# The order of TensorE's jobs in a self-attention step: a plain score unit behind each score unit

## The chip, the cores and the metric

The kernel runs on one core of a Trainium2 chip. The metric is the device time of one execution in microseconds; the median of three runs is given, with the lowest and the highest. Besides these runs there is one profiled execution, from which all durations below are read.

## The reference, cut to what matters

The program is a vision transformer over 64 images (four layers, width 128, eight heads of 16), followed by a cross attention between the two halves of the batch and a mixture of eight experts. The part that the change touches is the self-attention inside the four layers, on 197 tokens an image:

```
y = layernorm(h, ln1_w[i], ln1_b[i])
q, k, v = split(y @ qkv_w[i] + qkv_b[i])             # 8 heads of 16
attn = softmax(einsum('bhnd,bhmd->bhnm', q, k) * scale)
h = h + (einsum('bhnm,bhmd->bhnd', attn, v)) @ proj_w[i] + proj_b[i]
```

## The kernel before

Everything of one layer's attention runs image by image, in a software pipeline. One step (the function `step` in `self_attention`, L702 on TensorE) holds work of several images at once: the exact scores, exponentials and values of image s, the row maxima of image s+1 and s+2, the projections of image s+2, the transposed input of image s+3, and the end of image s-1. A layer has 64 full steps plus some in which the pipeline fills and empties. Each engine has its own hand-written list of what it does in a step, in an order that never varies; the engines meet at semaphores only.

An image's eight heads are worked off in four units of two heads. The jobs of TensorE (PE in the profile) in a step are these; the letters tell which part of the 128x128 array they use:

- score unit (R), L597: exact float32 scores of two heads, keys against shifted queries. A head has 16 features and is stored in 32 rows, so the array is used as row tiles of 32 rows (`tile_position=(lo, 0)`): units 0 and 2 use the row tiles at 0 and 32, units 1 and 3 those at 64 and 96. Four matmuls of 198 columns, 8 in the profile, since each float32 one is carried out twice. ScalarE (ACT) takes the exponential (L1049) from the two banks `score`, and the next score unit waits for it (`exp_ready`).
- plain unit (R), L566: the same scores roughly, in float16, of the image ahead, only to find each row's maximum. Four matmuls of 197 columns, with the same rule for the row tiles. VectorE (DVE) reduces them to the negated maximum (L1282) from the two banks `plain`; the next plain unit waits for that (`max_taken`).
- value quad (C), L638: exponentials times values of four heads, which uses the array as column tiles of 32 columns (`tile_position=(0, HROWS * j)`).
- all others (F) use the whole array: `project` Q and K (L538), `back` E0 (L677), `values` (L549), `turn_heads` (L688), `max_job` M (L581, the transpose of the maxima), `project_out` (L698), `turn_rows` (L525).

Two links matter below. M turns the four units' maxima of image s+1; VectorE's `shift_queries` (L1297) adds them to the queries and signals `a_taken_M`; score unit 0 of the next step waits for it. And VectorE's list holds, in this order: maximum 3, the last part of the statistics, `shift_queries`, maximum 0 of the image two ahead, `end_projected`; so maximum 0 always comes after the shift, and plain unit 1 of the next step waits for maximum 0.

In step n=2 of each layer, `warm_up` (L618) adds five large matmuls ahead of value quad 0.

Of the kernel before, what the change touches and what calls it, by code (L numbers as in the profile page):

```python
# [70 lines left out]
def until(engine, semaphore, base, each, count):  # L71

    if not isinstance(count, int) or count > 0:
        engine.wait_ge(semaphore, base * (BATCH * each) + count)
# [26 lines left out]
def run_steps(engine, step):  # L101

    for n in range(FIRST, LOOP_FROM):
        step(Step(0, n))
    with engine.Fori(0, LOOPS) as i:
        for u in range(SLOTS):
            step(Step(i, LOOP_FROM + u))
    for n in range(LOOP_FROM + LOOPS * SLOTS, LAST):
        step(Step(0, n))
# [76 lines left out]
def fusion_kernel(nc, d, out):  # L186
    with ExitStack() as ctx:
# [282 lines left out]
        def _(pe):  # L470
# [39 lines left out]
            def job_bank(T, name, s, base):  # L510

                before = T.before(name, s)
                if before is not None:
                    until(pe, T.taken[before[0]], base, 1, T.turn(*before))
                return work[T.cross][T.bank[name]], T.image(name, s)
# [12 lines left out]
            def project(T, s, base, name):  # L528

                n = T.image(name, s)  # L530
                if not n.valid:
                    return
                ps, _ = job_bank(T, name, s, base)
                if name in ("Q", "Q0", "K0"):
                    until(pe, T.taken["T"], base, 1, n.n + 1)
                side = 0 if name[0] == "Q" else 2
                for at, g in enumerate([int(name[1])] if T.cross else range(2)):
                    mm = pe.matmul(ps[:, at * T.nq:(at + 1) * T.nq], wqk[:, side + g, :], yT[:, n.u, 0:T.nq],  # L538
                                   start=True, stop=True)
                mm.then_inc(T.done[name], 1)  # L540
# [12 lines left out]
            def plain_unit(T, n, base, w):  # L553

                if not n.valid:
                    return
                if w == 0:
                    until(pe, T.q16_ready, base, 1, n.n + 1)
                    until(pe, T.k16_ready, base, 1, n.n + 1)
                until(pe, T.max_taken, base, T.units, n.n * T.units + w)  # L560
                h0, tiles = T.unit[w]
                for t in tiles:
                    _, rows, _, col = T.tiles[t]
                    for j in range(2):
                        lo = HROWS * ((h0 + j) % 4)
                        mm = pe.matmul(plain2[0:rows, j, (t * T.nq if len(tiles) > 1 else 0):][:, 0:T.nk],  # L566
                                       q16[lo:lo + HROWS, n.u % 2, h0 // 4, col:col + rows],
                                       k16[lo:lo + HROWS, T.kv(n).u, h0 // 4, 0:T.nk],
                                       start=True, stop=True, tile_position=(lo, 0))
                mm.then_inc(T.plain_ready, 1)  # L570

            def max_job(T, s, base, name):

                n = T.image(name, s)
                if not n.valid:
                    return
                ps, _ = job_bank(T, name, s, base)
                until(pe, T.max_taken, base, T.units, n.n * T.units + (6 if name == "M0" else T.units))
                for at, g in enumerate([int(name[1])] if T.cross else range(2)):
                    for t, (_, rows, _, col) in enumerate(T.tiles):  # L580
                        mm = pe.transpose(ps[:, at * T.nq + col:at * T.nq + col + rows], negm[0:rows, n.u % 2, t, g, :],  # L581
                                          ident[0:rows, 0:rows])
                mm.then_inc(T.done[name], 1)

            def score_unit(T, n, base, w):

                if not n.valid:
                    return
                h0, tiles = T.unit[w]
                if w == 0:  # L590
                    until(pe, T.taken["M"], base, 1, n.n + 1)
                until(pe, T.exp_ready, base, T.units, n.n * T.units + w)
                for t in tiles:
                    _, rows, _, col = T.tiles[t]
                    for j in range(2):
                        lo = HROWS * ((h0 + j) % 4)
                        mm = pe.matmul(score2[0:rows, j, (t * T.nq if len(tiles) > 1 else 0):][:, 0:T.nq],  # L597
                                       kf[lo:lo + HROWS, T.kv(n).u, h0 // 4, col:col + rows],
                                       qa[lo:lo + HROWS, n.u % 2, h0 // 4, 0:T.nq],
                                       start=True, stop=True, tile_position=(lo, 0))  # L600
                mm.then_inc(T.score_ready, 1)
# [16 lines left out]
            def warm_up():  # L618

                for _ in range(WARM):  # L620
                    pe.matmul(outp[0][:, 0:4 * P].rearrange("p (r c) -> p r c", r=4), ident[:, :],
                              ident[:, :].unsqueeze(1).to_broadcast([P, 4, P]), start=True, stop=True)

            def value_quad(T, n, base, k):

                if not n.valid:
                    return
                if k == 0:
                    until(pe, T.taken["V"], base, 1, n.n + 1)
                    until(pe, T.out_ready, base, 1, n.n)  # L630
                    if n.k == LOOP_FROM - 1:
                        warm_up()
                until(pe, T.exp_ready, base, T.units, n.n * T.units + (2 * k + 2))
                for t in range(2):
                    rows = T.tiles[t][2]
                    for j in range(4):
                        w = 2 * k + j // 2
                        mm = pe.matmul(outp[0][HROWS * j:HROWS * (j + 1), k * T.nq:(k + 1) * T.nq],  # L638
                                       vaug[0:rows, n.u, t, 4 * k + j, :],
                                       ring[0:rows, w % T.ring, j % 2, t * T.nq:(t + 1) * T.nq],  # L640
                                       start=(t == 0), stop=(t == 1), tile_position=(0, HROWS * j))
                mm.then_inc(T.pv_done, 1)
# [20 lines left out]
            def back(T, s, base, name, tiles):  # L663

                n = T.image(name, s)
                if not n.valid:
                    return
                ps, _ = job_bank(T, name, s, base)
                if name == "E0" and T.cross:
                    for g in range(2):  # L670
                        until(pe, T.taken[f"O{g}"], base, 1, n.n + 1)
                elif name == "E0":
                    until(pe, T.out_ready, base, 1, n.n + 1)
                for k, t in enumerate(tiles):
                    col = T.tiles[t][3]
                    for c in range(2):
                        mm = pe.transpose(ps[0:RT, (2 * k + c) * P:(2 * k + c + 1) * P], oT[:, c, col:col + RT], ident[:, :])  # L677
                mm.then_inc(T.done[name], 1)
# [23 lines left out]
            def self_attention(T, base):  # L702
                wv = wqkv[:, 2 * DIM:3 * DIM]

                def step(s):
                    score_unit(T, s, base, 0)
                    value_quad(T, s.at(-1), base, 1)
                    plain_unit(T, s.at(1), base, 1)
                    project(T, s, base, "Q")
                    score_unit(T, s, base, 1)  # L710
                    project(T, s, base, "K")
                    plain_unit(T, s.at(1), base, 2)
                    back(T, s, base, "E0", (0, 1))
                    score_unit(T, s, base, 2)
                    value_quad(T, s, base, 0)
                    plain_unit(T, s.at(1), base, 3)
                    values(T, s, base, wv)
                    turn_heads(T, s, base)
                    score_unit(T, s, base, 3)
                    max_job(T, s, base, "M")  # L720
                    plain_unit(T, s.at(2), base, 0)
                    project_out(T, s, base)
                    turn_rows(T, s, base)

                run_steps(pe, step)
# [1156 lines left out]
```

## Time and profile before

| | us |
|---|---|
| median of three runs | 7262.65 |
| lowest, highest | 7216.89, 7271.89 |
| profiled execution | 7316.58 |
| its span in the trace | 7314.5 |
| PE busy | 6492.8 (89%) |
| DVE busy | 4852.0 (66%) |
| ACT busy | 3737.1 (51%) |
| POOL (GpSimd) busy | 2793.2 (38%) |

The profiled execution is 54 us above the median. A row of the timeline gives the start of a group of like instructions, then the time to the end of its last one; the matmuls overlap in the array and their ends are modelled, so for PE the distance from one row's start to the next row's start is what a job costs. The mean granted TensorE clock of the whole execution is 0.930 of full speed.

### The profile page before, as it was taken

How to read it: one execution, taken by the hardware profiler on the slowest of the kernel's cores; microseconds unless marked ns; L12 is line 12 of the kernel's file. 1: busy time of each engine (PE TensorE's matmuls, PEld its weight loads, DVE VectorE, ACT ScalarE, POOL GpSimd, SP SyncE). 2: the span in 40 equal slices, each digit the busy share in tenths (PEclk: the TensorE clock that was granted, in tenths of full speed). 3: DMA queues.
4: the chain of work that ended last, by engine and by line, in shares of the span. 5: the costliest groups of instructions: out<-in, count | busy, mean ns of one | idle time of the engine just before them, and what ended most of it. 6: DMA issues, size and time to landing. Idle time of an engine off the chain costs nothing. (4 is left out here: it accounts for less than half of the span.)

```text
span 7314.5 us, 174003 instructions
## 1 busy us (share of the span) xinstructions
PE 6492.8 (89%) x56074; PEld 4619.8 (63%) x56074; DVE 4852.0 (66%) x11472; ACT 3737.1 (51%) x7618; POOL 2793.2 (38%) x3188
## 2 busy tenths in 40 slices
PE   5779999799997999879998379999969999999998
PEld 4656666666666666666666334444457777777777
DVE  2224555645556555655556857777779999999999
ACT  1115555455554555545555235565525555555555
POOL 0002222322222222222222522222237777777777
PEclk8778999989998999989999779999959999999999
DMA  9990000000000000000000000000000000000000
GB/s 145 154 138 1 0 0 2 2 1 0 0 2 2 1 0 0 2 2 0 0 0 1 0 1 0 0 0 0 1 23 5 5 5 5 5 5 5 5 5 6
DMA packets 85206, 96.83 MB, mean 13 GB/s; under 512 B 7090, under 2 KB 80867, under 8 KB 81987
## 3 DMA queue, kind: packets, MB, share of 16 engines
q1 hardware_dynamic: 85059, 94.93, 8.2%
q8 instruction: 85, 1.39, 0.1%
q14 instruction: 62, 0.51, 0.0%
HBM read 85.93 MB, written 8.98 MB: 13 GB/s over the span
## 5 line engine op out<-in xcount | busy, mean ns | idle before, releaser
L1282 DVE TENSOR_REDUCE big<-plain 99x4 f32<-99x788 f32 (+2 forms) x1792 | 1559.7, 870 | 1352.3 <-PE plain L566 1347.8
L1806 POOL TENSOR_TENSOR att<-vaug,att 128x550 f16<-128x550 f32 x768 | 1055.7, 1394 | 278.7 <-DVE att L1637 278.7
L1049 ACT ACTIVATE att<-score 99x792 f32<-99x792 f32 x1024 | 851.3, 831 | 565.1 <-PE score L597 552.0
L597 PE MATMUL score<-big 32*99 32x198 f32 x8192 | 969.6, 355 | 3.0 <-ACT att L1049 2.1
L1692 POOL CAST big<-big 128x396 f16<-128x396 f32 (+1 forms) x320 | 173.7, 543 | 1653.6 <-ACT big L990 1632.7
L1167 ACT ACTIVATE vaug<-plain,vec_f 128x275 f32<-128x275 f32 x1024 | 448.3, 487 | 601.9 <-PE plain L884 356.5
L597 PEld LDWEIGHTS score<-big 32*99 32x99 f32 x8192 | 617.3, 164 | 171.4 <-issue 65.8
L566 PE MATMUL plain<-big 32*99 32x197 f16 (+2 forms) x5632 | 626.1, 278 | 55.3 <-DVE big L1282 48.4
L566 PEld LDWEIGHTS plain<-big 32*99 32x99 f16 (+1 forms) x5632 | 267.4, 120 | 544.0 <-issue 294.1
L1637 DVE CAST att<-vaug 128x550 f16<-128x550 f32 x768 | 471.7, 654 | 6.8 <-ACT vaug L1167 4.7
L1619 DVE TENSOR_TENSOR vaug<-vaug,parts 128x275 f32<-128x275 f32 x512 | 461.9, 902 | 17.6
L638 PE MATMUL outp<-att,vaug 99*32 99x198 f32 (+1 forms) x8192 | 461.1, 343 | 1.3 <-ACT att L1049 1.3
L884 PE MATMUL plain<-hilo,big 128*128 128x275 f16 x3072 | 460.2, 287 | 0.0
L1167 ACT ACTIVATE vaug<-score,vec_f 128x275 f32<-128x275 f32 x1024 | 446.8, 496 | 0.6 <-PE score L884 0.6
L884 PE MATMUL score<-hilo,big 128*128 128x275 f16 x3072 | 446.2, 282 | 0.0
L1726 POOL TENSOR_TENSOR xn<-h,mv 99x256 f32 (+3 forms) x320 | 210.9, 659 | 585.9 <-DVE rs L1257 585.9
L1060 ACT ACTIVATE att<-score 99x1100 f32<-99x1100 f32 (+1 forms) x320 | 347.4, 1086 | 168.3 <-PE score L614 168.2
L897 PE MATMUL outp<-att,big 128*128 128x275 f16 x3072 | 425.9, 290 | 1.4 <-POOL att L1806 1.4
L1702 POOL CAST big<-big 128x396 f16<-128x396 f32 (+1 forms) x320 | 174.9, 546 | 641.0 <-ACT big L1000 641.0
L1736 POOL TENSOR_TENSOR h<-h,row_m 99x256 f32 x256 | 186.8, 731 | 552.5 <-DVE xn L1262 552.5
L1806 POOL TENSOR_TENSOR probs<-vaug,probs 128x550 f16<-128x550 f32 x256 | 346.7, 1371 | 82.0 <-DVE probs L1637 82.0
L897 PEld LDWEIGHTS outp<-att,big 128*128 128x128 f16 x3072 | 306.8, 100 | 74.2 <-POOL att L1806 2.1
(201 smaller groups left out, 12801.0 us busy)
## 6 DMA issues: line engine op xcount, KB each, us to landing
big<-in_x SPq DMA_DIRECT2D x43, 588.0 KB, 13.3
big<-in_x SPq DMA_DIRECT2D x43, 567.0 KB, 16.8
att<-in_x SPq DMA_DIRECT2D x21, 588.0 KB, 13.3
att<-in_x SPq DMA_DIRECT2D x21, 567.0 KB, 16.7
vaug<-in_w SPq DMA_DIRECT2D x16, 256.0 KB, 2.8
out<-h SPq DMA_DIRECT2D x64, 49.5 KB
out<-h SPq DMA_DIRECT2D x64, 49.0 KB
h<-in_txt SPq DMA_DIRECT2D x1, 2464.0 KB
```

What stands on the lines that cost most here:

```text
L566: mm = pe.matmul(plain2[0:rows, j, (t * T.nq if len(tiles) > 1 else 0):][:, 0:T.nk], q16[lo:lo + HROWS, n.u % 2, h0 // 4, col:col + rows], ...
L597: mm = pe.matmul(score2[0:rows, j, (t * T.nq if len(tiles) > 1 else 0):][:, 0:T.nq], kf[lo:lo + HROWS, T.kv(n).u, h0 // 4, col:col + rows] ...
L638: mm = pe.matmul(outp[0][HROWS * j:HROWS * (j + 1), k * T.nq:(k + 1) * T.nq], vaug[0:rows, n.u, t, 4 * k + j, :], ring[0:rows, w % T.ring, ...
L884: mm = pe.matmul(bank[:, 0:NALL], wparts[:, 2 * e, w, c, :], y16[:, u, y, 0:NALL], start=(k == 0), stop=(k == 2))
L897: mm = pe.matmul(outp[e % 2][:, 0:NALL], wparts[:, 2 * e + 1, w, c, :], hid16[e % 4][:, y, c, :], start=(c == 0 and k == 0), stop=(c == 3 ...
L1049: act.activation(ring[0:rows, w % T.ring, :, 0:len(tiles) * T.nq], score2[0:rows, :, 0:len(tiles) * T.nq], ACT.Exp).then_inc(T.exp_ready, 1)
L1060: act.activation(ring4[w][0:rows, :, :], score4[0:rows, :, 0:T.nq], ACT.Exp).then_inc(T.exp_ready, 1)
L1167: act.activation(hid[:, e % 2, c, :], (plain + score)[c][:, 0:NALL], ACT.Gelu, bias=vec_f[:, 2 + 4 * e + c:3 + 4 * e + c], scale=1.0 / (XS ...
L1282: dve.tensor_reduce(cols, src[:, :, :, 0:T.nk], AX.X, ALU.max, negate=True).then_inc(T.max_taken, 1)
L1619: dve.tensor_tensor(acc[:, u, :], acc[:, u, :], part_out, ALU.add).then_inc(e_acc, 1)
L1637: dve.tensor_copy(hid16[e % 4][:, 0, k:k + 2, :], hid[:, e % 2, k:k + 2, :]).then_inc(e_hi, 1)
L1806: pool.tensor_tensor(hid16[e % 4][:, 1, k:k + 2, :], hid[:, e % 2, k:k + 2, :], hid16[e % 4][:, 0, k:k + 2, :], ALU.subtract).then_inc(e_l ...
```

## The change

Only the order of TensorE's list in a self-attention step changes. Each plain unit, which stood behind a value quad, a projection or M, is put directly behind a score unit. The lists of all other engines, all waits and all data stay as they are.

```diff
--- before.py
+++ after.py
@@ -704,21 +704,21 @@
 
                 def step(s):
                     score_unit(T, s, base, 0)
+                    plain_unit(T, s.at(1), base, 1)
                     value_quad(T, s.at(-1), base, 1)
-                    plain_unit(T, s.at(1), base, 1)
                     project(T, s, base, "Q")
                     score_unit(T, s, base, 1)
+                    plain_unit(T, s.at(1), base, 2)
                     project(T, s, base, "K")
-                    plain_unit(T, s.at(1), base, 2)
                     back(T, s, base, "E0", (0, 1))
                     score_unit(T, s, base, 2)
+                    plain_unit(T, s.at(1), base, 3)
                     value_quad(T, s, base, 0)
-                    plain_unit(T, s.at(1), base, 3)
                     values(T, s, base, wv)
                     turn_heads(T, s, base)
                     score_unit(T, s, base, 3)
+                    plain_unit(T, s.at(2), base, 0)
                     max_job(T, s, base, "M")
-                    plain_unit(T, s.at(2), base, 0)
                     project_out(T, s, base)
                     turn_rows(T, s, base)
```

First place: TensorE, end of a steady step, from score unit 3 to project_out (`score<-wproj,onT`). L566 is the plain unit, L581 is M, the L74 rows compute or wait in the engine's sequencer. Before:

```order
L597 MATMUL score<-big 99x198 [waits a_exp_ready]
L597 MATMUL score<-big 99x198 x3
L74 ISA [waits a_taken_E0]
L581 MATMUL score<-ident,big 128x99 [waits a_max_taken]
L581 MATMUL score<-ident,big 128x99 x3
L74 ISA [waits a_k16_ready,a_q16_ready]
L566 MATMUL plain<-big 99x197 [waits a_max_taken]
L566 MATMUL plain<-big 99x197 x3
L698 MATMUL score<-wproj,onT 99x128 [waits a_taken_E1]
L698 MATMUL score<-wproj,onT 99x128
L74 ISA [waits a_taken_V]
```

Now:

```order
L597 MATMUL score<-big 99x198 [waits a_exp_ready]
L597 MATMUL score<-big 99x198 x3
L74 ISA [waits a_k16_ready,a_q16_ready]
L566 MATMUL plain<-big 99x197 [waits a_max_taken]
L566 MATMUL plain<-big 99x197 x3
L74 ISA [waits a_taken_E0]
L581 MATMUL score<-ident,big 128x99 [waits a_max_taken]
L581 MATMUL score<-ident,big 128x99 x3
L698 MATMUL score<-wproj,onT 99x128 [waits a_taken_E1]
L698 MATMUL score<-wproj,onT 99x128
L74 ISA [waits a_taken_V]
```

Plain unit 0 stood between M and project_out and now stands ahead of M; behind M there are only project_out and turn_rows, and then score unit 0, which waits for `a_taken_M`.

Second place: TensorE, start of a steady step, from score unit 0 (L597) to projection Q (L538); L638 is the value quad. Before:

```order
L597 MATMUL score<-big 99x198 [waits a_exp_ready,a_taken_M]
L597 MATMUL score<-big 99x198 x3
L638 MATMUL outp<-att,vaug 32x198 [waits a_exp_ready]
L638 MATMUL outp<-att,vaug 32x198 x7
L74 ISA
L566 MATMUL plain<-big 99x197 [waits a_max_taken]
L566 MATMUL plain<-big 99x197 x3
L538 MATMUL misc<-yT,wqk 128x198 [waits a_taken_T]
```

Now:

```order
L597 MATMUL score<-big 99x198 [waits a_exp_ready,a_taken_M]
L597 MATMUL score<-big 99x198 x3
L74 ISA
L566 MATMUL plain<-big 99x197 [waits a_max_taken]
L566 MATMUL plain<-big 99x197 x3
L638 MATMUL outp<-att,vaug 32x198 [waits a_exp_ready]
L638 MATMUL outp<-att,vaug 32x198 x7
L538 MATMUL misc<-yT,wqk 128x198 [waits a_taken_T]
```

Plain unit 1, which waits for maximum 0 (`a_max_taken`), now stands ahead of the value quad, and so the value quad is queued behind that wait.

## Rows read from the trace of the kernel before

**Rows 1.** Windows; columns: us, busy PE, PEld, DVE, ACT, POOL, PEclk, DMA, GB/s

```profile
1470.00:1498.00 28.00, 28.00 (x156) 17.95 (x150) 8.54 (x16) 10.01 (x19) 4.57 (x8) 0.50 0.00 1
1600.00:1800.00 200.00, 200.00 (x2042) 137.27 (x2042) 112.03 (x246) 118.97 (x226) 55.62 (x94) 1.00 0.00 0
1300.00:1430.00 130.00, 97.17 (x734) 91.37 (x734) 101.98 (x424) 66.52 (x157) 37.14 (x51) 1.00 0.00 0
```

**Rows 2.** Timeline of one steady step; columns: start, us, engine, line, operation, tiles

```profile
1699.73 0.56 PE L581 MATMUL score<-ident,big 99*128 99x99 f32 x4
...
1700.23 0.37 PE L566 MATMUL plain<-big 32*99 32x197 f16 x4
1700.43 0.57 DVE L1297 TENSOR_TENSOR big<-score,big 128x396 f32<-128x396 f32 x1 [1.16 <-PE score L581]
...
1700.53 0.68 PE L698 MATMUL score<-wproj,onT 128*99 128x128 f32 x4
1700.92 0.97 DVE L1282 TENSOR_REDUCE big<-plain 99x4 f32<-99x788 f32 x1
...
1701.04 0.34 PE L525 MATMUL misc<-ident,xn 99*128 99x99 f32 x2
...
1701.31 0.92 PE L597 MATMUL score<-big 32*99 32x198 f32 x8
...
1702.15 0.88 PE L638 MATMUL outp<-att,vaug 99*32 99x198 f32 x16
...
1702.96 0.37 PE L566 MATMUL plain<-big 32*99 32x197 f16 x4
...
1703.27 0.94 PE L538 MATMUL misc<-yT,wqk 128*128 128x198 f32 x4
...
1704.13 0.92 PE L597 MATMUL score<-big 32*99 32x198 f32 x8
...
1704.98 0.94 PE L538 MATMUL score<-yT,wqk 128*128 128x198 f32 x4
...
1705.85 0.37 PE L566 MATMUL plain<-big 32*99 32x197 f16 x4
...
1706.15 0.68 PE L677 MATMUL score<-ident,oT 128*99 128x128 f32 x4
...
1706.76 0.92 PE L597 MATMUL score<-big 32*99 32x198 f32 x8
...
1707.60 0.88 PE L638 MATMUL outp<-att,vaug 99*32 99x198 f32 x16
...
1708.41 0.37 PE L566 MATMUL plain<-big 32*99 32x197 f16 x4
...
1709.50 0.92 PE L597 MATMUL score<-big 32*99 32x198 f32 x8
...
1710.34 0.56 PE L581 MATMUL score<-ident,big 99*128 99x99 f32 x4
```

**Rows 3.** Timeline of PE and DVE in the cross attention

```profile
4496.48 0.72 PE L614 MATMUL score<-big 32*99 32x275 f32 x8
...
4497.02 0.28 PE L566 MATMUL plain<-big 32*99 32x274 f16 x2
...
4497.35 0.73 DVE L1282 TENSOR_REDUCE big<-plain 99x2 f32<-99x548 f32 x1 [0.42 <-PE plain L566]
...
4498.13 0.32 PE L566 MATMUL plain<-big 32*99 32x274 f16 x2 [0.17 <-DVE big L1282]
```

**Rows 4.** Timeline of PE: projection Q, second layer, before and after warm_up

```profile
1471.62 1.69 PE L538 MATMUL misc<-yT,wqk 128*128 128x198 f32 x4
...
1490.91 1.69 PE L538 MATMUL misc<-yT,wqk 128*128 128x198 f32 x4
...
1512.16 0.94 PE L538 MATMUL misc<-yT,wqk 128*128 128x198 f32 x4
...
2127.93 0.94 PE L538 MATMUL misc<-yT,wqk 128*128 128x198 f32 x4
```

## The prediction

> **What bounds the kernel now.** I read the windows first. In a steady stretch of the attention PE is busy without a break (200.00 of 200.00) at a granted clock of 1.00, while DVE is busy 112.03 and ACT 118.97 of 200 [rows 1]. The timeline then gives the step: M starts at 1699.73 and the next M at 1710.34, so 10.61 us an image, and PE's jobs follow each other without an idle mark [rows 2]. The reader is to see two things there. First, PE's order is a chain of its own, so what a job costs is the distance to the next start. Second, a small part of that time is not streaming.
>
> That second part is the **switch** between the three ways of using the array (row tiles R, column tiles C, whole array F). project_out and E0 have the same shape (4 records of 128 columns). project_out, followed by another F job, costs 0.51 (1700.53 to 1701.04); E0, followed by a score unit, costs 0.61 (1706.15 to 1706.76): leaving a way costs 0.10. turn_rows, entered from F and left to R, has two records of 99 columns and costs 0.27, so two records are 0.17 and four 0.34; M has four, is entered and left by a switch, and costs 0.50: entering costs 0.06 [rows 2]. A switch is 0.16. Of a plain unit's 0.30 to 0.31, then, 0.15 is streaming.
>
> In the present order a step has 16 switches. In the new one it has 10: R (score 0, plain 1), C, F (Q), R, F (K, E0), R, C, F (values, turn_heads), R, F (M, project_out, turn_rows).
>
> **The change part by part.** Six switches less: 6 x 0.16 = 0.96 us a step.
>
> The four plain units change their neighbour. What one costs behind a score unit lies between 0.00 (wholly beside it) and 0.15 (its streaming behind the score's); below nothing is excluded, since it is the same work. The nearest rows: a score unit's 8 records on two row tiles take 0.84 - 0.16 = 0.68, while K's 4 records of as many columns on the whole array take 0.87 - 0.16 = 0.71 [rows 2]. So two row tiles stream at the same time. In the cross attention 8 records of 275 columns on four row tiles take 0.54 to the plain unit behind them [rows 3]: 0.48 without the entry, two records deep at 0.24, and with no exit paid. So four row tiles stream at once, and R behind R pays no switch. Here score unit w and the plain unit behind it always lie on different pairs of row tiles (0 and 32 against 64 and 96), so I take 0.00. That the plain's row tiles are free while the score's are busy is in no row, since in the cross attention the score takes all four; the 0.15 stays for the range. The Trainium skill ("TensorE: Matmul & The Clock Gate", Packing small matmuls) has matmuls start and end strictly in order, each further tile adding about 4 ns; by that the four plain units would cost some 0.06 us a step in place of 0.00, and the sum would come out 14 us higher.
>
> PE's work alone would then be 10.61 - 0.96 - 4 x 0.15 = 9.05 us. **But a wait takes part of it back.** From M, VectorE's chain runs: M at 1699.73, shift 1700.43 to 1701.00, maximum 0 1700.92 to 1701.89 [rows 2]. Score 0 needs the shift; it starts at 1701.31, 0.31 after the shift's end. Plain unit 0, 0.30 us, filled that time. With it gone, PE's own work from M to score 0 is 0.06 + 0.34 + 0.45 + 0.17 + 0.10 = 1.12 us (entry, M, project_out, turn_rows, exit), and the chain still needs 1.31 + 0.27 = 1.58. I take 1.58 (the 0.31 is the price with no other wait seen between; the least latency a row shows from VectorE to PE is 0.05, from 4498.08 to 4498.13 [rows 3], and with that score 0 could come 0.26 earlier). So score 0 now waits 0.46. Then plain unit 1 needs maximum 0: its end is 1701.89 - 1699.73 = 2.16 behind M, and 0.05 for the latency gives 2.21; score 0's own start gives 1.58 + 0.60. So plain 1 starts at 2.21 in either case, which makes the uncertain 0.31 harmless. Plain 1 is late, and value quad 1 is queued behind it, and all of PE's list behind that; nobody else is kept, since ACT has its exponential 0 from score 0.
>
> The new step, from M to M: 2.21 to plain 1; plain 1 0.31; value quad 0.81; Q 0.86; score 1 with plain 2 0.85; K and E0 0.87 + 0.61 - 0.16 = 1.32; score 2 with plain 3 0.85; value quad 0.81; values and turn_heads 1709.50 - 1708.41 - 0.31 = 0.78; score 3 with plain 0 0.85 [rows 2]. **Sum 9.65 us, 0.96 less than 10.61.** The other engines: ACT has 118.97 / 200 x 10.61 = 6.3 us of work in a step of 9.65, DVE 5.9. All four plain units reach their maxima earlier against M except maximum 0, which is held by the shift ahead of it on DVE. POOL's casts and SP's queue aren't moved past anything.
>
> How often: from the first Q at full clock behind warm_up (1512.16) to the last (2127.93) are 615.77 / 10.61 = 58 steps, in each of four layers: 58 x 0.96 = 55.7 us a layer. Before warm_up PE runs at 0.50 of its clock [rows 1], with a step of 19.29 [rows 4]. There PE's saving scales with the step, 1.56 x 19.29 / 10.61 = 2.8, and the wait vanishes (1.12 x 1.82 = 2.04, over the chain's 1.6 to 1.9). About two such full steps: 5.6 us. A layer gains 61 us, four 245 us. The profiled execution would go from 7316.6 to 7072, the median from 7262.65 to **7018 us**.
>
> **The rivals.** (a) The plain units stream behind the score units: three of them (plain 1 sits at the chain's end anyway) cost 0.15, a step 10.10. 4 x (58 x 0.51 + 2 x 2) = 134 us: 7128. For it: no row with score and plain on different row tiles. Against it: the two rows on simultaneous tiles. Chance 0.17, and 0.08 that it is half so (7073).
>
> (b) The chain through M is not as long as I read it, and PE's 9.05 us come through: 4 x (58 x 1.56 + 5.6) = 384 us: 6878. It needs maximum 0 to end 0.5 us earlier, which nothing brings about. 0.04.
>
> (c) It makes no difference, because the removed switches come back as another drain, for instance at the sequencer's L74 rows that now stand between score and plain. Against it: the cross attention has such pairs without a gap. 7250; chance 0.05.
>
> (d) Slower: **PE's clock falls** in the steady steps. Place: M, project_out and turn_rows, then the new wait of 0.46 before score 0. At 0.50 clock PE can be busy without a break, 28.00 of 28.00, and the clock stays where it is until warm_up [rows 1], so a fall would last for the rest of a layer. A step would then be 19.29 - 2.8 = 16.5, 6.9 more than 9.65; from 61 / 6.9 = 9 such steps a layer on, the kernel is slower than before. If it fell halfway in each layer: 4 x 29 x 6.9 = 800 us, less 245: 7820. Against it: in the MLP PE is busy 97.17 of 130.00, with a clock of 1.00 [rows 1], and the new step has PE busy 95%. From M to score 0 nothing but 0.30 us of plain work goes. The Trainium skill speaks for it ("TensorE: Matmul & The Clock Gate", PE-mode transpose): transposes don't count as busy for the clock gate, and M and turn_rows are transposes, now next to a wait. The stretch from M to score 0 is as long as it was (1.58), so I give it 0.06.
>
> **How the numbers follow.** The forecast has 0.60, (a) with its half 0.25, (b) 0.04, (c) 0.05, (d) 0.06. The range reaches from 6975 (the forecast, less the spread of the runs, 0.6%) to 7140 (case (a)); it holds the forecast and (a). A difference under 1% can't be told from none. Faster by over 1%, below 7190: 0.89. Within 1%: 0.05. Slower: 0.06.
>
> **What would show it.** In the profile after: a step of 9.65; project_out and M 0.10 closer; 0.85 from each score unit to the job behind its plain unit (1.00 in case (a)); a wait of PE on DVE's L1297 ahead of score 0 and on L1282 ahead of plain 1, about 0.5 us together. A PEclk row below 1.00 within a layer behind warm_up would be case (d). I am wrong too if ACT's exponential turns out to hold a score unit.

## The result

The changed kernel takes 6974.84 us (median of ten runs, 6942.43 to 7022.28) against 7267.27 us before (ten runs, 7216.89 to 7327.18). The medians differ by 292 us. The ratio on record is 0.9613, with a 95% interval of 0.9579 to 0.9647, which is 256 to 306 us less. The forecast was 245 us less, at 7018 us; the measured time lies on the lower end of the range of 6975 to 7140, to within 0.2 us, and so the gain was at its upper end. The profiled execution went from 7316.58 to 6982.24 us, 334 us less.

Page of the changed kernel, span and busy time:

```profile
span 6980.2 us, 174027 instructions
...
PE 6146.3 (88%) x56074; PEld 4463.0 (64%) x56074; DVE 4883.9 (70%) x11472; ACT 3759.6 (54%) x7618; POOL 2793.1 (40%) x3188
```

Windows of the changed kernel, the columns as in [rows 1]: a layer start, then 500 us of steady steps.

```profile
1330.00:1365.00 35.00, 26.83 (x137) 18.60 (x138) 10.55 (x15) 10.98 (x23) 12.73 (x21) 0.50 0.04 9
1400.00:1900.00 500.00, 489.11 (x5605) 352.35 (x5604) 313.50 (x676) 334.39 (x622) 152.94 (x260) 1.00 0.00 0
```

PE, never idle before (200.00 of 200.00, [rows 1]), now is for 10.9 of 500 us, at a granted clock of 1.00 (the waits themselves are longer, but the modelled ends of the matmuls reach into them). DVE went from 56% to 63% busy, ACT from 59% to 67%: the same work in less time.

Timeline of a steady step of the changed kernel, from M to M, without most rows of ACT and DVE and of the weight loads (PEld); it answers to [rows 2]:

```profile
1602.43 0.56 PE L581 MATMUL score<-ident,big 99*128 99x99 f32 x4
...
1602.82 0.60 PE L698 MATMUL score<-wproj,onT 128*99 128x128 f32 x4
1603.12 0.57 DVE L1297 TENSOR_TENSOR big<-score,big 128x396 f32<-128x396 f32 x1 [1.91 <-PE score L581]
...
1603.26 0.34 PE L525 MATMUL misc<-ident,xn 99*128 99x99 f32 x2
1603.61 0.97 DVE L1282 TENSOR_REDUCE big<-plain 99x4 f32<-99x788 f32 x1
...
1603.74 0.59 PEld L597 LDWEIGHTS score<-big 32*99 32x99 f32 x8 [0.34 <-DVE big L1297]
1603.75 0.92 PE L597 MATMUL score<-big 32*99 32x198 f32 x8
...
1604.63 0.17 PEld L566 LDWEIGHTS plain<-big 32*99 32x99 f16 x4 [0.30 <-DVE big L1282]
1604.63 0.37 PE L566 MATMUL plain<-big 32*99 32x197 f16 x4
...
1604.93 0.88 PE L638 MATMUL outp<-att,vaug 99*32 99x198 f32 x16
1605.05 0.98 DVE L1282 TENSOR_REDUCE big<-plain 99x4 f32<-99x788 f32 x1
...
1605.74 0.94 PE L538 MATMUL misc<-yT,wqk 128*128 128x198 f32 x4
...
1606.61 0.41 PE L597 MATMUL score<-big 32*99 32x198 f32 x2
...
1606.64 0.37 PE L566 MATMUL plain<-big 32*99 32x197 f16 x4
...
1606.86 0.67 PE L597 MATMUL score<-big 32*99 32x198 f32 x6
...
1607.46 0.94 PE L538 MATMUL score<-yT,wqk 128*128 128x198 f32 x4
...
1607.63 0.98 DVE L1282 TENSOR_REDUCE big<-plain 99x4 f32<-99x788 f32 x1 [1.21 <-PE plain L566]
...
1608.76 0.41 PE L597 MATMUL score<-big 32*99 32x198 f32 x2
...
1612.04 0.56 PE L581 MATMUL score<-ident,big 99*128 99x99 f32 x4
```

M to M is 9.61 us here; from the sixth projection Q (L538) of a layer to the last, 58 distances, the mean is 9.633, against 10.617 before. The chain that the prediction feared is to be seen at the top. M starts at 1602.43; the shift runs until 1603.69; score 0 starts at 1603.75; maximum 0 ends at 1604.58; plain unit 1 starts at 1604.63, 2.20 behind M. The weight loads ahead of both name what they waited for: VectorE's shift (L1297) and its maximum (L1282). Further down, the score unit with its plain unit takes 0.85 (1606.61 to 1607.46), what the score unit took alone [rows 2]. The plain unit's group starts at 1606.64, between the score's first two records and its other six.

Where the 334 us of the two profiled executions lie: 58 steps in four layers at 0.984 each are 228 us. The distance from the first projection Q of a layer to the sixth took 71.2, 72.5, 72.5 and 72.5 us before and 66.3, 55.4, 57.2 and 57.3 us after, 53 us less in all. The first projection Q of the first layer comes 37 us earlier (547.87 and 510.80): that is the embedding stage, in which nothing was changed, and this time moved between 452 and 555 us in the thirteen profiles, whatever the order. Much of the spread of the runs lies there: from the first projection Q to the end, the two profiles of the changed kernel and that of the experiment with the same step (e1 below) took 6469.4, 6475.1 and 6469.6 us, while their whole spans are 6980.2, 6961.4 and 6929.0. The other 16 us lie in the ends of the layers and in later stages and weren't followed up. 228 + 53 = 281 explains the medians' 292 within their spread.

### The profile page after: what moved, and what is told of

Read it like the earlier page. It is cut to its first block and busy times, and to the rows that moved or that the text cites. A ratio compares the mean times of both kernels' runs of the same rounds, so it can differ in the third digit from the quotient of the medians.

```text
span 6980.2 us, 174027 instructions
## 1 busy us (share of the span) xinstructions
PE 6146.3 (88%) x56074; PEld 4463.0 (64%) x56074; DVE 4883.9 (70%) x11472; ACT 3759.6 (54%) x7618; POOL 2793.1 (40%) x3188
## 5 line engine op out<-in xcount | busy, mean ns | idle before, releaser
L1282 DVE TENSOR_REDUCE big<-plain 99x4 f32<-99x788 f32 (+2 forms) x1792 | 1559.7, 870 | 793.6 <-PE plain L566 754.9
L1049 ACT ACTIVATE att<-score 99x792 f32<-99x792 f32 x1024 | 851.4, 831 | 497.3 <-PE score L597 483.8
L597 PE MATMUL score<-big 32*99 32x198 f32 x8192 | 958.9, 352 | 56.9 <-DVE big L1297 40.6
L597 PEld LDWEIGHTS score<-big 32*99 32x99 f32 x8192 | 611.6, 163 | 242.5 <-issue 64.9
L566 PE MATMUL plain<-big 32*99 32x197 f16 (+2 forms) x5632 | 623.8, 277 | 51.1 <-DVE big L1282 43.9
L1297 DVE TENSOR_TENSOR big<-score,big 128x396 f32<-128x396 f32 x256 | 146.3, 571 | 512.7 <-PE score L581 512.7
L566 PEld LDWEIGHTS plain<-big 32*99 32x99 f16 (+1 forms) x5632 | 266.6, 119 | 345.7 <-DVE big L1282 268.5
L1619 DVE TENSOR_TENSOR vaug<-vaug,parts 128x275 f32<-128x275 f32 x512 | 461.2, 901 | 17.6
L638 PE MATMUL outp<-att,vaug 99*32 99x198 f32 (+1 forms) x8192 | 457.0, 341 | 1.3 <-ACT att L1049 1.3
```

The lines of the kernel that those rows point to most:

```text
L1049: act.activation(ring[0:rows, w % T.ring, :, 0:len(tiles) * T.nq], score2[0:rows, :, 0:len(tiles) * T.nq], ACT.Exp).then_inc(T.exp_ready, 1)
L1282: dve.tensor_reduce(cols, src[:, :, :, 0:T.nk], AX.X, ALU.max, negate=True).then_inc(T.max_taken, 1)
L1619: dve.tensor_tensor(acc[:, u, :], acc[:, u, :], part_out, ALU.add).then_inc(e_acc, 1)
```

## The experiments

**Plain unit 0 back behind M (e1).** Does the move of plain unit 0 bring anything?

```diff
 score_unit(T, s, base, 3)
-plain_unit(T, s.at(2), base, 0)
 max_job(T, s, base, "M")
+plain_unit(T, s.at(2), base, 0)
```

> The changed kernel with plain unit 0 put back behind M; plain units 1 to 3 stay behind their score units. Theory (the step is held by the chain M, shift, maximum 0, plain unit 1, 2.20 us from M): plain unit 0 and its two switches only fill time in which PE waits, so the step stays at 9.63 us and the wait ahead of score 0 shrinks. Time as the changed kernel, 6975, within 15 us. Rival (each moved plain unit is worth a quarter of the gain of 0.98 us, without a chain): step 9.88 us, some 7032 us.

Measured: 6970.32 us (four runs, 6931.02 to 7028.86), ratio to before 0.9649 (0.9595 to 0.9704), step 9.63. Timeline of this kernel, from M to the value quad:

```profile
1607.72 0.56 PE L581 MATMUL score<-ident,big 99*128 99x99 f32 x4
...
1608.21 0.37 PE L566 MATMUL plain<-big 32*99 32x197 f16 x4
1608.42 0.57 DVE L1297 TENSOR_TENSOR big<-score,big 128x396 f32<-128x396 f32 x1 [1.91 <-PE score L581]
...
1608.90 0.97 DVE L1282 TENSOR_REDUCE big<-plain 99x4 f32<-99x788 f32 x1
...
1609.30 0.92 PE L597 MATMUL score<-big 32*99 32x198 f32 x8
...
1609.93 0.37 PE L566 MATMUL plain<-big 32*99 32x197 f16 x4
```

Twelve switches in place of ten, and the same step. Score 0 starts 1.58 behind M, as in the kernel before, and plain unit 1 at 2.21, held by maximum 0 (until 1609.87). So behind M the chain sets the length, and what PE does in it is free. The rival is out.

**Only plain unit 0 moved (e2).**

```diff
 score_unit(T, s, base, 3)
+plain_unit(T, s.at(2), base, 0)
 max_job(T, s, base, "M")
-plain_unit(T, s.at(2), base, 0)
```

(against the kernel before)

> The kernel before with only plain unit 0 moved ahead of M. The prediction took 0.31 us from the shift's end to score 0 as a fixed price; by that M to score 0 stays 1.58 and the step stays 10.61 (7267 us). Against it the trace of the changed kernel has score 0 at 0.06 behind the shift's end, 1.32 behind M: then the step is 10.61 - 0.26 = 10.36, and the time 7267 - 232 x 0.25 = 7209 us. Rival without any chain (0.31 saved whole, with two switches): 10.30, 7195.

Measured: 7182.23 us (seven runs, 7159.68 to 7197.66), ratio 0.9913 (0.9882 to 0.9945), step 10.42, between 10.36 and 10.61. The loop holds four copies of the step, and the distances go 10.36, 10.36, 10.48, 10.49. One of the longer kind:

```profile
1659.36 0.56 PE L581 MATMUL score<-ident,big 99*128 99x99 f32 x4
...
1660.06 0.57 DVE L1297 TENSOR_TENSOR big<-score,big 128x396 f32<-128x396 f32 x1 [1.16 <-PE score L581]
...
1660.81 0.92 PE L597 MATMUL score<-big 32*99 32x198 f32 x8 [0.27 <-DVE big L1297]
```

The shift ends at 1660.63 and score 0 starts 0.18 later, where in the step of the changed kernel shown above it was 0.06. In the trace the wait for the shift is carried by the weight load in two copies and by a register instruction of PE's sequencer in the other two. So the latency is 0.05 to 0.18, and 0.31 was never a latency: score 0 was held by PE's own list before. The steps account for 232 x 0.197 = 46 us, the measured medians (7248.40 before) for 66; the rest is within the spread. The theory's step of 10.36 holds in two copies of four, and both rivals (10.61 and 10.30) are out.

**The same row tiles (e3).** The heads of two plain units exchanged in pairs, on TensorE and in VectorE's `max_unit` alike, so that each plain unit lies on the row tiles of the score unit ahead of it.

```diff
-h0, tiles = T.unit[w]
+h0, tiles = T.unit[w if T.cross else w ^ 1]
```

> The changed kernel with the heads of plain units 0 and 1, and of 2 and 3, exchanged, so that every plain unit lies on the same row tiles (0 and 32, or 64 and 96) as the score unit ahead of it. The order of jobs, their count and all waits are the same. Theory (a plain unit streams beside the score unit because its row tiles are free): each of plain 2, 3 and 0 now costs its streaming, 0.15 us, and the step goes from 9.63 to about 10.08, time 6975 + 232 x 0.45 = 7079. Rival (only the missing switches bring the gain, and a plain unit is free behind any score unit): step 9.63, no change.

Measured: 7080.93 us (five runs, 7058.12 to 7151.42), ratio 0.9761 (0.9716 to 0.9806), step 10.15. Timeline of this kernel:

```profile
1601.97 0.92 PE L597 MATMUL score<-big 32*99 32x198 f32 x8 [0.27 <-DVE big L1297]
...
1604.71 0.92 PE L597 MATMUL score<-big 32*99 32x198 f32 x8
...
1605.46 0.34 PE L566 MATMUL plain<-big 32*99 32x197 f16 x4
...
1605.73 0.94 PE L538 MATMUL score<-yT,wqk 128*128 128x198 f32 x4
```

Score unit to the job behind its plain unit is now 1.02 (1604.71 to 1605.73) instead of 0.85, and the plain unit starts behind the score unit's last record instead of among the first. Three times 0.17 is the 0.51 by which the step is longer. So the gain of the steady step has two sources, and the prediction's case (a) is what happens without free row tiles.

**M earlier (e4).** M between turn_heads and score unit 3.

```diff
 turn_heads(T, s, base)
+max_job(T, s, base, "M")
 score_unit(T, s, base, 3)
 plain_unit(T, s.at(2), base, 0)
-max_job(T, s, base, "M")
```

> The changed kernel with M one place earlier, between turn_heads and score unit 3, so that score 3 and plain 0 cover the shift. The switches stay at 10. Theory (PE waits 0.53 us a step on the chain behind M, and its own work is 9.10): the chain is covered, and the next holder is ScalarE's exponential 3, which ends 1.79 behind score 3 and lets score 0 start 1.84 behind it, where PE's own work is 1.63: step 9.10 + 0.21 = 9.31, time 6975 - 232 x 0.32 = 6901. Rival (the wait only moves, since M then waits for maximum 3 and the step keeps its length): 9.63, 6975.

Measured: 6920.13 us (four runs, 6905.28 to 6961.76), ratio 0.9566 (0.9517 to 0.9616), step 9.35. Timeline of this kernel:

```profile
1605.86 0.50 PE L581 MATMUL score<-ident,big 99*128 99x99 f32 x4
...
1606.30 0.41 PE L597 MATMUL score<-big 32*99 32x198 f32 x2
...
1606.50 0.57 DVE L1297 TENSOR_TENSOR big<-score,big 128x396 f32<-128x396 f32 x1 [0.91 <-PE score L581]
...
1607.26 0.83 ACT L1049 ACTIVATE att<-score 99x792 f32<-99x792 f32 x1 [0.76 <-PE score L597]
...
1608.14 0.25 PEld L597 LDWEIGHTS score<-big 32*99 32x99 f32 x4 [0.34 <-ACT att L1049]
1608.14 0.41 PE L597 MATMUL score<-big 32*99 32x198 f32 x2
```

The shift now runs beside score 3 and ends at 1607.07, over 1 us ahead of score 0. Score 0 starts at 1608.14, 1.84 behind score 3 (1606.30), and its idle mark names ACT's L1049, the exponential that ends at 1608.09: the next holder, at the place and the distance that were worked out. So covering the chain gave back 0.29 us a step (9.63 to 9.35), until the exponential became the holder.

**The changed kernel once more (e5)**, for its layer starts. The sums in this expectation run from the first projection Q to the sixth projection K, not Q, and so are 1.7 to 1.8 us too long; between projections Q, as in the section on the result, they are 71.2 to 72.5 before and 66.3, 55.4, 57.2 and 57.3 after.

> The changed kernel once more, unchanged, for a second look at its layer starts. From the first projection Q of a layer to the sixth took 73.0 to 74.2 us in the profile before, and 68.1, 57.1, 58.9 and 59.1 in the one after, where in three layers TensorE's clock came back to full before warm_up. Theory (the denser step lets the clock rise by itself in many layer starts, not in all): again between 57 and 69 us, with at least one layer under 62. Rival (it was chance of one execution): all four layers at about 68. Steady step 9.63 in both.

Measured: 6964.11 us (four runs, 6921.09 to 6994.34), ratio 0.9604 (0.9545 to 0.9662), step 9.63. From the first to the sixth projection Q: 57.2, 55.6, 67.5 and 64.5 us. Two layers lie under 62, as the theory had it, and the rival is out. The clock was back at full before warm_up in three layers of four, as in the first profile: the duration of warm_up tells it, 4.56 us at full clock and longer where a part ran at half, and here it took 4.56, 4.56, 6.75 and 4.56. In the fourth layer the clock came back only about 1 us ahead of warm_up (it is 0.50 until 3000 and 0.58 in the mean of the 5.7 us up to warm_up), which is why that layer saved less. In the second layer of the first profile:

```profile
1369.49 1.68 PE L538 MATMUL misc<-yT,wqk 128*128 128x198 f32 x4
1371.10 0.41 PE L597 MATMUL score<-big 32*99 32x198 f32 x2
...
1371.94 0.94 PE L538 MATMUL score<-yT,wqk 128*128 128x198 f32 x4
...
1379.75 0.94 PE L538 MATMUL misc<-yT,wqk 128*128 128x198 f32 x4
...
1383.62 4.56 PE L621 MATMUL outp<-ident 128*128 128x512 f32 x10
```

Projection Q takes 1.68, and K, 2.5 us later, 0.94; the warm_up (L621) comes 12 us after that and takes 4.56 instead of the 7.06 of the same layer before. In the profile before no layer did this (5.82 to 7.25).

**Without warm_up**, the new order (e6) and the old one (e7).

```diff
-if n.k == LOOP_FROM - 1:
-    warm_up()
```

> The changed kernel without warm_up. Theory (in the new order the clock rises by itself): most layers reach 1.00 within the first ten steps, the time is 6975 less four warm_ups of 4.5 to 7 us, 6930 to 7050. Rival (it needs warm_up wherever it did not rise in the fill): a layer that misses it stays at 0.50 with steps of 16.8, 7.2 more each, some 415 us a layer, so 7400 and more.

> The kernel before without warm_up. Theory (in the old order the clock never rises by itself once it has fallen): all four layers at 0.50 with steps of 19.29, 8.7 more each: 7267 + 4 x 58 x 8.7 = 9280. Rival (it rises by itself a little later, as in the new order): under 7500.

Measured: the new order 6949.18 us (four runs, 6918.16 to 6965.91), the old one 9366.32 us (four runs, 9330.23 to 9412.91), ratios to the kernel before 0.9578 (0.9526 to 0.9631) and 1.2915 (1.2839 to 1.2992). Windows of the new order without warm_up, in the fourth layer, and of the old order without it, in the second:

```profile
3030.00:3530.00 500.00, 489.08 (x5608) 352.32 (x5608) 313.61 (x676) 334.42 (x622) 153.70 (x260) 1.00 0.00 0
2950.00:3000.00 50.00, 49.67 (x326) 33.69 (x324) 17.60 (x33) 19.59 (x37) 8.87 (x15) 0.50 0.00 1
```

```profile
2100.00:2900.00 800.00, 800.00 (x4486) 510.26 (x4484) 252.57 (x538) 269.36 (x497) 122.03 (x207) 0.50 0.00 0
```

In the old order PE is busy 800.00 of 800.00 us at a clock of 0.50, and stays there in all four layers: 61 steps of 16.7 to 19.29 us in each. In the new order the layers had 4, 2, 1 and 4 such long steps and were then at 1.00 until their end, though PE was as good as always busy in them too (49.67 of 50.00). Both theories hold and both rivals are out. This is a difference in kind that the prediction did not have.

**Warm_up at image 0 (e8)**, together with M early.

```diff
-if n.k == LOOP_FROM - 1:
+if n.k == 0:
     warm_up()
```

> Experiment e4 (M ahead of score unit 3) with warm_up at image 0 instead of image 2 of each layer. In e4's profile the first to the sixth projection Q took 68.8 to 69.0 us in each layer, two of the steps at half clock with 15.3 and 16.9 us. Theory (warm_up lifts the clock wherever it stands, and the steady work holds it): the two or three steps at half clock become 9.35, 15 to 18 us less a layer, 6920 - 4 x 16 = 6856. Rival (the clock falls again at once, in the gaps of the fill): 6920 or up to 30 us more.

Measured: 6873.74 us (six runs, 6839.93 to 6937.72), ratio 0.9473 (0.9432 to 0.9514), step 9.35. This beats both kernels: 101 us under the changed one. After warm_up every step of every layer was at full clock. It is 46 us under e4's median where 64 were expected; the spreads of the two (56 and 98 us) leave the size open, but the profiles give it. The expectation's 68.8 to 69.0 us run up to the sixth projection K again; from the first to the sixth projection Q it is 67.1 to 67.3 in e4, and here 52.6, 52.7, 46.5 and 52.7, 64 us less in the four layers together.

**Which part lifts the clock?** Three of the above without warm_up: e3 (as e9), e4 (as e10) and e1 (as e11).

> Experiment e3 (plain units behind the score units, but on the same row tiles) without warm_up. It has the new order's ten switches and no streaming side by side. Theory (the clock rises by itself because each step holds its work in less time, whichever part shortens it): e3's step at half clock is 18.1 us, between 16.8 (rises) and 19.29 (never rises); in e3's own profile one layer of four was back at full before warm_up, so the layers rise within the first ten or twenty steps: 7081 plus 0 to 200 us. Rival (only the plain unit beside the score unit lifts it): at least one layer stays at half clock to its end, 58 x 8 = 460 us each, 8900 if all four do.

> Experiment e4 (M ahead of score unit 3) without warm_up. At half clock its step is 16.86, as in the changed kernel, but in e4 no layer was at full clock before warm_up. Theory (the same work in the same time rises as in e6): within a few steps more, 6920 within 60 us. Rival (the place of M decides too): it stays at half clock, 6920 + 4 x 58 x 7.5 = 8660.

> Experiment e1 (plain unit 0 back behind M) without warm_up. At half clock its step is 17.55. Theory (time per step decides): it rises by itself a little later than the changed kernel did, 6970 to 7150. Rival: it stays at half clock in some layers, 460 us each.

Measured, two runs each: 7211.97 us (7114.93 and 7309.01), 6889.96 (6875.35 and 6904.57; ratio 0.9484, 0.9348 to 0.9620) and 7003.55 (6988.38 and 7018.72; ratio 0.9641, 0.9502 to 0.9779). The first has no ratio, since its two runs are 194 us apart. In the longer one, which was profiled, the four layers take 148 us more than in e3's profile, in steps at half clock, so the number of these steps seems to differ between executions; its counts in the table are those of one execution. All three medians lie where the theories put them. Steps at half clock in the four layers, by the trace (distances between projections K over 13 us, from the third on):

| kernel without warm_up | step at half clock, us | steps at half clock in layers 1 to 4 |
|---|---|---|
| the old order | 19.29 | 61, 61, 61, 61 (all) |
| new, same row tiles (e9) | 18.1 | 3, 4, 11, 11 |
| new, plain unit 0 back behind M (e11) | 17.6 | 0, 3, 1, 0 |
| new, M early (e10) | 16.9 | 6, 1, 3, 4 |
| the new order (e6) | 16.8 | 4, 2, 1, 4 |

All four variants of the new order came back to full clock by themselves in all sixteen layers, e9 as well, which has no plain unit streaming beside a score unit. So streaming side by side isn't needed for it, and the three rivals of these expectations are out. Nor is a pause of PE: in the third layer of e9 PE is busy 190.00 of 190.00 us at 0.50 (from 2300 to 2490), and then the clock is back. That a shorter step, with the same work in it, is what lifts the clock fits the two ends of the table and e9; but the middle rows don't follow the step's length, and the profiles with warm_up don't either. By the duration of warm_up (4.56) the clock was back by its start in all four layers of e1 (step at half clock 17.6) and in one of e3 (18.1), but in none of e4 (6.74 to 6.90), whose step is shorter (16.9). What in the order lifts the clock is not shown.

## Why the prediction came out as it did

**The switches.** Right in mechanism and size. 0.16 for a switch came from comparing like jobs with different neighbours [rows 2]. After, K and E0 next to each other take 1.30 (1607.46 to 1608.76) where 1.32 was worked out. The profile after also allows what the prediction could not do, to compare a job with itself: M, left without a switch, costs 0.39 instead of 0.50, and project_out, entered without one, 0.44 instead of 0.51. The means over some fifty steps differ by 0.094 and 0.078 us, so a switch is 0.17.

**The plain unit beside the score unit.** Right at its end of 0.00: 0.85 in the profile after. The other end, 0.15, is what e3 gave with busy row tiles (0.17). The rule cited there from the Trainium skill ("TensorE: Matmul & The Clock Gate", Packing small matmuls), of about 4 ns for each further tile, would put some 0.016 us on each unit, an estimate from that page's figure. Nothing of it is to be seen here: from a score unit's start to the next job it is 0.84 to 0.85 us in the steady steps before, without the plain unit, and in those after, with it. The strict order of starts that the Trainium skill states at the same place isn't what the records show here: the plain unit's group starts at 1606.64 and six of the score unit's eight records from 1606.86 on, although all eight stand ahead of it in PE's list. Its end is reported late, though: VectorE starts the maximum 0.99 behind the plain unit's start (1607.63), where it is 0.42 behind plain unit 1, which runs alone (1604.63 and 1605.05). That the completion is signalled in the list's order fits this and wasn't tested.

**The wait behind M.** Right in size: 2.21 was worked out from M to plain unit 1, 2.20 came out, and the step was 9.65 against 9.63. One of its two links was wrong. The 0.31 us between the shift's end and score 0 was taken as a price of the chain; it was PE's own work, and the latency is 0.05 to 0.18 (e2). It made no difference, because maximum 0 is the later of the two links, as the text said. Alone (e2) it would have: there, by the prediction's own steps, nothing would have been gained, and the steps gave 46 us. (The 1.58 is written there as 1.31 + 0.27; the rows give 1.27 to the shift's end and 0.31 behind it. The 0.60 from score 0 to plain unit 1 stands in no row, and nothing hangs on it.) ScalarE's exponential held no score unit: the one of unit 3 ended at 1603.37, ahead of the shift.

**The steps ahead of warm_up.** This is the term that was mis-sized: four times 5.6 us, 22 in all, and 53 came out (in the second profile, 44). The step at half clock was 16.8, 2.5 less, near the 2.8 worked out. What was missing is that in the new order TensorE's clock comes back before warm_up in some layers: in the first profile such a layer's start is 15.2 to 17.1 us shorter than before, and 4.9 us where it doesn't. The prediction took from the window at 0.50 [rows 1] that the clock stays where it is until warm_up. In the old order it does in all four layers (e7), in the new one it doesn't (e6).

**The range.** The sum was 47 us short of the medians' 292: 31 of them are the layer starts and 5 the steps (228 against 4 x 55.7), and the rest is within the spread. The range's lower end was the forecast less the spread of the runs; no term stood behind it for a larger gain. That the measured 6974.84 falls on it and not clearly below is luck.

**The rivals.** (a) is out for this kernel and real for e3. (b), the chain not binding, is out by e1 and e4. (c), a drain between score and plain, is out by the 0.85. (d), the clock falling in the steady steps, didn't happen in any of the profiles with the new order, and the runs without warm_up point the other way: the clock comes back by itself in the new order and not in the old one. Of the rule that transposes don't count as busy (the Trainium skill, "TensorE: Matmul & The Clock Gate", PE-mode transpose) nothing was seen: M, turn_rows and the wait stand within 1.4 us, and the clock held 1.00. No run was made to isolate it.

## What to carry to other kernels

On an array that is used in several ways, write the order so that jobs of one way stand together, and put two small jobs with different row tiles next to each other: the second was free here. Read the cost of a switch from like jobs with different neighbours, and before moving a filler out of a stretch, ask which other engine's chain it covered. A stretch at half clock with PE always busy need not stay so: here it depended on the order of the same jobs. So look at the layer starts too, and test with the warm-up removed.

## What the runs showed of the hardware

- The same matmuls, in two orders, with PE as good as always busy at half clock in either (800.00 of 800.00 us, 49.67 of 50.00): in the one TensorE's granted clock stayed at 0.50 (the 1.2 GHz level) for whole layers, in the other it came back to 1.00 (2.4 GHz) after 1 to 4 long steps. That is 9366 against 6949 us.
- A change between row tiles, column tiles and the whole array cost 0.17 us at full clock: 0.09 on leaving and 0.08 on entering.
- A float16 unit on two free row tiles behind a float32 unit on the other two costs less than 0.02 us; on the same row tiles it costs 0.17.
- From the end of VectorE's instruction to the start of the PE job that waits for it were 0.05 to 0.18 us, by the copy of the step in the loop.
